# Causal attention: the product with the values written by feature instead of by query

### What is the reference?

```python
attn = jnp.einsum('bhqd,bhkd->bhqk', q, k) / math.sqrt(HEAD_DIM)
attn = attn + alibi_bias(seq_len, N_HEADS)[None] + causal_mask(seq_len)[None, None]
attn = jax.nn.softmax(attn, axis=-1)
y = jnp.einsum('bhqk,bhkd->bhqd', attn, v)
y = y.transpose(0, 2, 1, 3).reshape(bsz, seq_len, n_embd)
return jnp.einsum('bsd,de->bse', y, W_o)
```

### What does the change do?

The values of a head (128 keys x 32 features) become the stationary operand and the turned probabilities (128 keys x 128 queries) the moving one. The four heads of a unit write four quarters of the PSUM partitions, so the output of a tile comes out by feature, four blocks of 128 features along the free axis. It then needs no transpose, but the inverse sums are needed by feature too: the item "turn" now spreads each head's column of inverse sums over 32 columns and multiplies it with the identity, 16 matmuls of 128 x 32 stationary by 128 moving. ScalarE copies the result to RT, and VectorE multiplies the output with RT straight into OT. The reciprocal is an operation of its own, earlier; "turn" moves from step 3 to step 2 and from step 7 to step 6; the wait for the scaled output moves to "proj".

```diff
             2: ([], [], [("v", 0, 0, 2)]),
-            3: ([("turn", 1, -1, 1)], [("v", 1, 0, 2)], [("proj", 1, -1, 1)]),
+            2: ([], [("turn", 1, -1, 1)], [("v", 0, 0, 2)]),
+            3: ([], [("v", 1, 0, 2)], [("proj", 1, -1, 1)]),
...
-            6: ([("k", 1, 1, 2)], [("q", 2, 1, 1)], [("k", 2, 1, 2), ("wy", 0, -2, 1)]),
-            7: ([("turn", 0, 0, 2)], [("wy", 1, -2, 1)], [("proj", 0, 0, 2)])})
+            6: ([("k", 1, 1, 2)], [("turn", 0, 0, 2), ("q", 2, 1, 1)], [("k", 2, 1, 2), ("wy", 0, -2, 1)]),
+            7: ([], [("wy", 1, -2, 1)], [("proj", 0, 0, 2)])})
...
-                    for k in range(len(st.blocks(t))):
-                        last = pe.matmul(ps[:, OB, c], PT[k][:, u % 2, h, :], V[:, k, c],
+                for k in range(len(st.blocks(t))):
+                    for h in range(4):
+                        c = slice((4 * w + h) * DH0, (4 * w + h + 1) * DH0)
+                        last = pe.matmul(ps[DH0 * h:DH0 * (h + 1), OB, w * P:(w + 1) * P], V[:, k, c], PT[k][:, u % 2, h, :],
                                          start=(k == 0), stop=(k == len(st.blocks(t)) - 1))
...
                 elif kind == "turn":
-                    pe.wait_ge(st.on_ready, b * TT + (n + 2))
-                    last = turn(o, On)
+                    pe.wait_ge(st.rinv_ready, b * TT + (n + 1))
+                    for w in range(KT_D):
+                        for h in range(4):
+                            last = pe.matmul(o[DH0 * h:DH0 * (h + 1), w * P:(w + 1) * P],
+                                             rinv[:, n, 4 * w + h:4 * w + h + 1].to_broadcast([P, DH0]), ident,
+                                             start=True, stop=True)
...
+                    pe.wait_ge(st.on_ready, b * TT + (n + 2))
                     last = project(o, lambda k: OT[:, k, :], lambda k: w_out[:, k, :])
...
+            def invert_sums(b, t):
+                dve.wait_ge(st.probs_ready, b * st.units + st.per_tile * (t + 1))
+                dve.reciprocal(rinv[:, t, 0:st.heads], rsum[:, t, 0:st.heads]).then_inc(st.rinv_ready, 1)
+
             def normalise_out(b, t):
+                dve.wait_ge(st.free[st.bank("turn", t)], st.use(b, "turn", t) + 1)
                 dve.wait_ge(st.pv_done, b * st.units + st.per_tile * (t + 1))
...
+                ch.done(dve.tensor_tensor(OT.rearrange("p k n -> p (k n)"), ps[:, OB, :], RT, ALU.mult))
+                dve.sem_inc(st.on_ready, 1)
```

More of the change, by code:

```diff
@@ L155, in __init__ @@
         self.on_ready = sem(f"{name}_on_ready")
+        self.rinv_ready = sem(f"{name}_rinv_ready")
         self.x_done = sem(f"{name}_x_done")
@@ L437, in decoder @@
         PTE = area(scr, 11776, 2, P, parts=4 * WIN)
-        On = area(scr, 12800, D)
+        RT = area(scr, 12800, D)
         OT = area(scr, 13312, KT_D, P)
@@ L524, in decoder @@
             1: ([], [], [("k", 3, 0, 2)]),
-            2: ([], [], [("v", 0, 0, 2)]),
-            3: ([("turn", 1, -1, 1)], [("v", 1, 0, 2)], [("proj", 1, -1, 1)]),
[2 rows of a table added]
             4: ([("x", 0, 1, 2)], [("x", 1, 1, 1)], []),
             5: ([("q", 0, 1, 2)], [("k", 0, 1, 1)], [("q", 1, 1, 2), ("wx", 0, -1, 1), ("wx", 1, -1, 2)]),
[1 row of a table removed]
-            7: ([("turn", 0, 0, 2)], [("wy", 1, -2, 1)], [("proj", 0, 0, 2)])})
[2 rows of a table added]
         banded = Banded(sem)
@@ L781, in work @@
                 needed = {"q": [("x", 0), ("x", 1)] if n == 0 else [], "e": [("v", 1 - n)],
-                          "proj": [("turn", n)]}.get(kind, [])
+                          }.get(kind, [])
                 copied(b, needed, (kind, n))
@@ L861, in work @@
                 else:
-                    last = act.copy(OT, o.rearrange(by_block, k=KT_D))
+                    act.wait_ge(st.on_ready, b * TT + (n + 1))
+                    last = act.copy(RT, o)
                 last.then_inc(st.free[st.bank(kind, n)], 1)
@@ L915, in work @@
                     return normalise_out(b, n)
+                if kind == "invert":
+                    return invert_sums(b, n)
                 if kind == "stats":
@@ L968, in order @@
                     parts = {0: ((), [("bb", 0, -2)], (), ()),
-                             1: ((), [("stats", 0, 1)], [("aa", 0, -2)], ()),
+                             1: ([("invert", 1, -1)], [("stats", 0, 1)], [("aa", 0, -2)], ()),
                              2: ((), [("den", 0, -2)], [("den", 1, -2)], ()),
@@ L972, in order @@
                              4: ([("wstats", 0, -1)], (), [("inverse", 2, -2), ("wnorm", 0, -1)], ()),
-                             5: ([("inverse", 3, -2)], (), (), [("num", 0, -2), ("y", 0, -2)]),
+                             5: ([("invert", 0, 0), ("inverse", 3, -2)], (), (), [("num", 0, -2), ("y", 0, -2)]),
                              6: ((), [("exponents", 0, -1)], (), [("exponents", 1, -1), ("exponents", 2, -1)]),
```

### Where does the old version spend its time?

How to read it: one execution, slowest core, us unless ns; L and a number is a source line. 1 busy time by engine, 2 the same in 40 slices (tenths; PEclk the granted TensorE clock), 3 DMA queues, 4 the chain that set the end, 5 groups by cost and what they waited for, 6 DMA issues and landing times.

```text
span 2411.3 us, 36353 instructions
## 1 busy us (share of the span) xinstructions
PE 2106.9 (87%) x11945; PEld 1673.4 (69%) x11960; DVE 1729.7 (72%) x2715; ACT 1183.4 (49%) x2150; POOL 687.1 (28%) x892
## 2 busy tenths in 40 slices
PE   6999999852799999999489999960899999999997
PEld 4776767641368777777267888850788888888885
DVE  4577777787846666666357776421899999999996
ACT  2444444423544333333233434311788888888884
POOL 1022222115520000000221221005145465465553
PEclk9999999965999999999799999655999999999998
DMA  5000000004200000000443334046124233143110
GB/s 224 1 1 9 9 9 9 10 9 180 105 13 13 13 13 13 13 14 13 64 99 85 78 87 85 2 179 244 37 78 180 71 138 145 43 150 135 43 48 5
DMA packets 85466, 160.68 MB, mean 67 GB/s; under 512 B 39482, under 2 KB 64314, under 8 KB 81152
## 3 DMA queue, kind: packets, MB, share of 16 engines
q1 hardware_dynamic: 68448, 113.75, 15.4%
q0 software_dynamic: 11312, 35.55, 4.1%
q10 hardware_dynamic: 5616, 10.23, 1.5%
HBM read 98.51 MB, written 33.18 MB: 55 GB/s over the span
## 4 chain that ended last, share of the span: by engine, by line
PE 76%; DVE 10%; POOL 4%; ACT 3%; issue 3%; DMA 2%; SPq 1%; DVEq 0%; ACTq 0%; POOLq 0%; PEldq 0%; another core or an unknown queue 0%
PE ps L688 23%; PE ps L2406 9%; PE ps L2408 9%; PE ps L2407 9%; PE ps L1429 5%; PE ps L1118 4%; PE ps L763 3%; PE ps L1140 2%; PE ps L694 1%; PE ps L2401 1%; PE ps L1413 1%; PE ps L1441 1%; POOL sorted_rows L2290 1%; PE ps L722 1%; PE ps L1129 1%
## 5 line engine op out<-in xcount | busy, mean ns | idle before, releaser
L2520 DVE TENSOR_TENSOR ring<-W,ring 128x1024 fp32r<-128x1024 f32 x390 | 468.2, 1248 | 30.3 <-ACT ring_last L2480 19.3
L2480 ACT CAST ring<-W 128x1024 fp32r x390 | 397.4, 1052 | 123.6 <-PE ps L2408 114.8
L688 PE MATMUL ps<-scr,W 128*128 128x256 f32 (+1 forms) x1408 | 331.3, 379 | 10.1 <-DVEq L1777 2.0
L688 PEld LDWEIGHTS ps<-scr,W 128*128 128x128 f32 (+1 forms) x1408 | 245.3, 184 | 44.3 <-issue 3.5
L688 PE MATMUL ps<-W,scr 128*128 128x512 f32 x512 | 253.8, 642 | 8.3 <-DVEq L1777 4.8
L2406 PE MATMUL ps<-ring,rows_turned 128*128 128x512 f32 x546 | 216.8, 397 | 6.4 <-DVE ring L2520 6.4
L2408 PE MATMUL ps<-ring,rows_turned 128*128 128x512 f32 x546 | 214.1, 392 | 0.0
L2407 PE MATMUL ps<-ring,rows_turned 128*128 128x512 f32 x546 | 214.0, 392 | 0.0
L2564 POOL TENSOR_SCALAR scr<-scr,cst 128x512 f32<-128x512 f32 x38 | 139.7, 3675 | 193.3 <-ACT scr L2463 193.1
L688 PEld LDWEIGHTS ps<-W,scr 128*128 128x128 f32 x512 | 99.8, 205 | 115.6 <-issue 104.2
L555 POOL TENSOR_TENSOR small<-small 128x2 f32<-128x2 f32 x120 | 30.8, 257 | 494.1 <-DVE small L548 487.7
(11 more groups left out here) (304 smaller groups left out, 4563.9 us busy)
## 6 DMA issues: line engine op xcount, KB each, us to landing
W<-in_w SPq DMA_DIRECT2D x16, 2048.0 KB, 12.5
W<-in_wo SPq DMA_DIRECT2D x8, 2048.0 KB, 18.0
sorted_rows<-scr POOLq DMA_DIRECT2D x1, 10062.0 KB, 44.5
rowb<-sorted_rows ACTq DMA_DIRECT2D x39, 256.0 KB, 2.7
query_rows<-q_high SPq DMA_DIRECT2D x64, 128.0 KB, 3.0
key_rows<-k_high SPq DMA_DIRECT2D x64, 128.0 KB, 3.2
W<-in_w_qkv SPq DMA_DIRECT2D x2, 3072.0 KB, 11.7
W<-in_ctx_t SPq DMA_DIRECT2D x8, 512.0 KB, 3.6
```

Of the source, the lines that this page charges most:

```text
L688: last = pe.matmul(o, w(k), x(k), start=(k == 0), stop=(k == KT_D - 1))
L2480: act.copy(ring[slot][:, 0, :], chunk_of_weights(off[c >= UPS], c)).then_inc(ex["chunk_high"], 1)
L2520: dve.tensor_tensor(ring[slot][:, 1, :], chunk_of_weights(off[c >= UPS], c), ring[slot][:, 0, :].bitcast(F32), ALU.subtract).then_inc(ex[" ...
```

### What were the times without the change?

| what | before |
|---|---|
| median of 3 runs | 2407.05 us (2402.83 to 2426.67) |
| the profiled execution | 2413.1 us, span 2411.3 us |
| PE busy over the span | 2106.9 us, 87% |
| VectorE (DVE) busy | 1729.7 us, 72% |
| ScalarE (ACT) busy | 1183.4 us, 49% |
| values product, L763 | 768 matmul records, 49.6 to 512.5 us |

### What happened to the run time?

Faster: a run takes 1.1% less time than it did.

The changed kernel takes 2387.04 us (median of 8 runs, 2378.53 to 2393.16), the kernel before 2415.35 us (8 runs, 2402.83 to 2426.67). The ratio is 0.9888 with a 95% interval of 0.9862 to 0.9914: 21 to 33 us less.

A forecast was written before the change was run, and what follows sets the result against it. It took TensorE to bound the attention stage, busy 228.27 of 240 us. Values product 44 us saved, less 19 for the turn and 5 for waits, gave 20 us saved and 2388 us, range 2365 to 2412.

The forecast's parts named there:

- The values product saves 44 us: Attention values product: tile-1 unit from 1.76 to 0.80 us, tile-0 unit from 0.81 to 0.40, 32 x (0.96 + 0.41) = 44 us.
- the 0.05 us a record of the forecast: Values product: estimated time per record with four heads overlapping in four column quarters, taken from the scores' 0.054 us.
- The turn costs 19 us more: Item turn: grows from 4 records in 0.44 us to 32 records in 1.6 us, 16 x 1.16 = 19 us back.
- the pace of the eight short records of the scores: Scores, four heads in four row quarters, 128 columns: 8 records in 0.43 us, 0.054 us a record.
- Waits eat 5 us: Where TensorE already waits for ScalarE's exponentials, that step's savings vanish; 5 us taken off.
- 228 of 240 us busy: Attention stage: TensorE busy 228.27 of 240 us, VectorE 176.65, so nearly all of TensorE's time counts.
- the forecast's 1.33 us: Wait of TensorE for ScalarE's exponentials in one step, cited as where the savings vanish.
- Sum of 20 us: Whole saving: 44 from the values product, less 19 for the turn, less 5 for waits.
- The way to slower: Column quarters do not overlap: values product unchanged, turns cost 49 us more, 2456 us; slower by over 1% had chance 0.11.
- the forecast's estimate for 128 columns: Values product: 128 streamed columns alone cost 0.115 us a record, at the 512-column matmul's pace, so no gain without overlap.
- The 49 us that it gave to a serial turn: Item turn without overlap: records at 0.11 us, each turn 3.5 us, 16 x 3.1 = 49 us more.

### Why was the prediction right in its time, and where two of its steps were not?

The predicted 2388 us, with a range of 2365 to 2412, met 2387.04 us. That it met it within 1 us is luck. The forecast took 20 us off a median of 2407.05 us from three runs; over eight runs the kernel before took 2415.35, and the change saved 28 us (21 to 33), so a base 8 us too low and a saving 8 us too small cancelled. The kernel became 1.1% faster, for which the forecast gave 0.40, less than the 0.49 for a change within 1%.

The main cause of the measured outcome is the one it named: with 32-column weights in four column quarters the four heads of a unit stream at the same time. A unit is four heads of one tile of 128 queries; one of tile 1 has two blocks of keys and 16 matmul records in its product with the values, one of tile 0 has one block and 8. A sequence is eight steps, each with the scores of one unit. When all four heads were put into one quarter, with the same number and shapes of matmuls, the kernel took 2432.55 us instead of 2387.04, and was slower than before. The sixteen records of a tile-1 unit then took 1.86 us instead of 0.57.

- **The values product saves 44 us.** Right in size. From start to start, with what the switch to the column quarters costs, a tile-1 unit saves 1.04 us in step 0 and 1.09 in step 1, a tile-0 unit 0.31 in step 3 and 0.36 in step 5: 32 x (1.07 + 0.34) = 45 us. The pace behind it was not the 0.05 us a record of the forecast. Eight records more cost 0.57 - 0.36 = 0.21 us, 0.026 each, so by an estimate from these two lengths a product pays about 0.15 us once, entering and leaving. The forecast had the pace too dear and left the entry out, and the two nearly offset each other. The Trainium skill, page "TensorEngine Tiling (Array Packing)", section "Key Properties", says that a change of tiling mode drains the engine. The trace goes the same way: between the starts of the last scores matmul and of the values product stood 0.24 us before and 0.33 after. That the drain is the cause of these 0.09 us is not shown.
- **The turn costs 19 us more.** The turn now spreads the inverse sums by feature instead of transposing the output. This term was mis-sized, twice too large. Its 32 records go through the quarters in one run and pay the entry once: 1.10 us from start to start against 0.52 for the four transposes, 16 x 0.58 = 9 us. The estimate had put the pace of the eight short records of the scores on a long run.
- **Waits eat 5 us.** This step failed: they eat about 14. TensorE was freed of 45 - 9 = 36 us, but the stage got shorter by 21.6 us, read at the first matmul of the next stage but one (705.6 and 684.0 us), or by 22.9, read at the last values product (512.5 and 489.6). The prediction took 228 of 240 us busy to mean that nearly all of TensorE's time counts. That average hides steps which TensorE does not set, or no longer sets once it has less to do.

  Step 4 kept 5.55 us and step 5 went from 9.44 to 9.55, though each holds a faster product: what sets them is VectorE's work, then the maxima, then ScalarE's exponentials and copies, which TensorE's next items wait for. Before the scores at the end of step 4 its matmuls waited 0.93 us, and wait 1.21 after the change; the forecast's 1.33 us there was the wait of the weight loads, which is now 1.61. With all four heads in one quarter, and so a slow product, the two steps still took 5.55 and 9.62 us; with VectorE's reciprocal put behind the maxima, step 5 fell to 8.99 us.

  In step 7 TensorE waits 2.45 us, 2.01 before the change, for VectorE's copy of the turned probabilities. Given to ScalarE, that copy brought 5.5 us up to the next stage but one, and in the steady sequences nearly all of the wait came back in step 0 behind VectorE's next operations. The 14 us are what is left of the two sums; the runs show where they go, not how they divide.
- **Sum of 20 us.** The errors of the last two terms, 10 us too dear and 9 too cheap, cancelled by luck: 21.6 us in the stage.
- **The way to slower, 2456 us if the quarters do not overlap.** The quarters do overlap. The pace it feared is real where they do not: in one quarter a record took 1.86 / 16 = 0.116 us, the forecast's estimate for 128 columns. With the values product serial and the turn still fast the kernel took 2432.55 us. The 49 us that it gave to a serial turn were not measured.

The change is not the only way to this time. With VectorE's copy of the turned probabilities given to ScalarE and nothing else changed, the old kernel took 2387.68 us; with that copy moved in the changed kernel as well, it took 2372.48.

The two profiled executions differ by 34.0 us (spans of 2411.3 and 2377.3), more than the stage's 21.6. The cross-attention stage, which the change does not touch, took 486 us in the profiled execution before and 471 after, at a mean granted clock of 0.81 and 0.84. In the kernel before with nothing but ScalarE's copy it also took 471.5 at 0.84, and in the changed kernel with all heads in one quarter 483 at 0.81, so neither the old code nor the new by itself makes it long. The windows of before, after, and before with that copy (window, length, busy of PE, PEld, DVE, ACT, POOL, clock, DMA share, GB/s):

```profile
1209.00:1695.00 486.00, 380.49 (x2376) 324.28 (x2389) 265.33 (x586) 155.26 (x241) 106.78 (x265) 0.81 0.38 107
```

```profile
1188.00:1659.00 471.00, 365.94 (x2375) 310.88 (x2388) 264.66 (x586) 154.88 (x241) 107.02 (x265) 0.84 0.40 110
```

```profile
1195.40:1666.90 471.50, 366.01 (x2376) 311.05 (x2389) 264.79 (x586) 155.02 (x241) 106.61 (x265) 0.84 0.39 110
```

The work is the same, TensorE's busy time is 15 us longer at the lower clock. What puts the clock there in one execution and not in another stays open, and so does what makes up the medians' 28 us beyond the stage, as one execution of each kernel was profiled.

### What carries over to other kernels?

A product with few output features (here 32) can be turned round so that the features are the stationary side and four heads fill four column quarters; here sixteen records then took 0.57 us, and 1.86 in one quarter. Price it from the records of other tiled matmuls, a fixed part for the entry and a small part for each record, and count what must be brought into the new layout.

Before a saving on the busiest engine is booked, lay the steps of one loop turn side by side and ask of each what its end waits for. A step whose end waits for another engine gives nothing back, however busy the first engine is on average: here 36 us of freed TensorE work shortened the stage by 22. And try the cheap edit on that wait first: moving one copy to another engine brought the old kernel as much as the whole change.

### What did the hardware show that was not expected?

The overlap of the quarters is nearly whole. Sixteen records took 0.57 us in four quarters and 1.86 in one, a factor of 3.3 with the entry included. Eight records more cost 0.21 us in four quarters and 1.86 - 0.99 = 0.87 in one, a factor of about 4. The Trainium skill, page "TensorE: Matmul & The Clock Gate", section "Measured speedup vs the span model", gives 2.38 for three column tiles and 512 streamed columns; this trace goes the same way with four tiles and 128 columns.

The wait in step 7 costs more than its length. Windows of the changed kernel: the wait, the 4 us behind it, and the 3 us after that (columns as above):

```profile
298.00:300.60 2.60, 0.27 (x4) 0.10 (x2) 2.41 (x6) 0.00 (x0) 0.00 (x0) 0.97 0.00 0
300.70:304.70 4.00, 3.98 (x24) 2.24 (x25) 3.84 (x6) 1.14 (x5) 0.00 (x0) 0.60 0.40 111
304.70:307.70 3.00, 3.00 (x14) 1.70 (x12) 2.47 (x5) 2.90 (x7) 0.24 (x1) 1.00 0.07 27
```

After TensorE had been busy for 0.27 of 2.6 us, the granted clock over the next 4 us was 0.60, so most of it ran at the lower of the two levels (1.2 of 2.4 GHz), and then 1.00 again. In the other four sequences whose step 7 is given above, the 4 us behind this wait had 0.50 to 0.61. The values product of that step took 1.08 us instead of 0.64. With T1 copied by ScalarE there is no wait, and the same stretch runs at full clock:

```profile
240.20:244.00 3.80, 3.80 (x30) 2.07 (x29) 3.54 (x8) 0.00 (x0) 0.00 (x0) 1.00 0.44 136
```

In the kernel before, where the wait was 2.01 us, the dip came in some sequences and not in others. Step 7 took 9.85 us where the clock stayed at 1.00, and 13.16 us where it was 0.53 for 4 us and 0.52 for the 3.2 us after them. So the changed kernel gains in step 7 only against the sequences with a dip: its shortest, 10.67 us, is longer than those 9.85.
